# A four-layer graph network on one core: signals of TensorE behind a drain in four edge passes, an fp32 maximum pass in layer 2, and POOL's side work in runs of three

## The chip, the cores and the metric

One core of one Trainium2 chip (trn2) runs the whole program in one launch. The metric is the device time of one execution in microseconds, as the median of several runs. Engines: PE (TensorE, with PEld for its weight loads), DVE (VectorE), ACT (ScalarE), POOL (GpSimd) and SP (SyncE), each with its own instruction stream; they meet only through semaphores.

## The reference: what is computed

Four layers over 3125 nodes of 256 features and 50000 edges. Each layer adds a graph part and then a feed-forward part to x, each of a layer-normalised x:

```
x = x + L0_gnn(ln(x)); x = x + L0_ffn(ln(x))     # degree-normalised sum over edges; 8 experts, 2 per row, and a shared one
x = x + L1_gnn(ln(x)); x = x + L1_ffn(ln(x))     # sum of relu(x[src] + edge_attr); 32 small experts, 1 per row
x = x + L2_gnn(ln(x)); x = x + L2_ffn(ln(x))     # attention with a softmax by source; 16 experts, 2 per row
x = x + L3_gnn(ln(x)); x = x + L3_ffn(ln(x))     # attention of 4 heads with a softmax by target; slice attention
```

The graph part of layer 2 is the one that the change rewrites in part:

```
proj_s, proj_t = feature @ W_s.T, feature @ W_t.T
z = leaky_relu(proj_s[src] + proj_t[dst], 0.2); e = (z @ W_attn.T)[:, 0]
m = segment_max(e, src); e_exp = exp(e - m[src]); alpha = e_exp / segment_sum(e_exp, src)[src]
out = segment_sum(feature[src] * alpha, dst) @ W_fc.T + b_fc
```

## The kernel before, in words

Nodes lie in 25 tiles of 125 rows (T = 25, PT = 125), with 256 features (D). Edges are sorted, once by target and once by source, into 415 tiles of 128 (NTE = 415), so that all edges of a tile belong to one node tile. The program is a chain of stages; a barrier (`meet`, lines 198 to 205) stands between them: every engine raises one semaphore, TensorE, VectorE and ScalarE on a drain, and waits for all five. Within a stage each engine has its own Python loop, and the order of its instructions is that of the loop; a `Mark` is a semaphore with a count (`mark.up` raises it, `mark.n(k)` waits for its k-th rise), a `Ring` the same for DMAs into a ring of buffers.

The edge sums of layers 0 and 1 (`EdgeSum`, from line 938): POOL gathers the 128 rows of tile k by an indirect DMA (line 959) into one of 8 buffers and reuses a buffer when its product is done (`summed`); VectorE makes the one-hot matrix of the tile's targets (978); layer 1 adds the edge attributes (983) and ScalarE takes the relu (1000); TensorE multiplies one-hot by rows in fp32 (1011), which raises `summed`; VectorE adds the product to the accumulator three tiles later (990). An fp32 product is two MATMUL records in the trace. Layer 0 sorts the source side beside it.

The expert stage (`Moe.expert_*`, from line 1345): for each of 56 or 64 tiles POOL gathers rows (1350), TensorE transposes them (1406, 1407), multiplies by the expert's first weights (1420), ScalarE applies the activation (1460), TensorE multiplies by the second (1431), VectorE copies out (1376). Transposes run one tile ahead of the first product in layer 0 and the second product follows three tiles behind the transposes. Beside it POOL does side work (`SideWork`): in layer 0, per tile, three scatters of edge-attribute rows (869) and two of the sort by source (793); POOL's queue holds gather, three, two.

Layer 2's projection (`L2Project`, from line 1940): per node tile both projections are stored by ScalarE (2044), VectorE puts the score term of each into a 257th column (2017, one per projection), and both are split in three bf16 parts by ScalarE and VectorE in turn (2036, 2009). The target side is written to `tabT` by SP (1981); the source side stays on chip. POOL issues three source scatters per product and the rest at the end; when they have landed, SP loads the sorted records (1984) and VectorE unpacks them.

Layer 2's maximum pass (`L2Max`, from line 2130): per edge tile POOL gathers the target side's three bf16 parts from `tabT` (2170) into one of 8 buffers; TensorE sums source and target side in six bf16 products of 257 columns (`split_sum`, lines 2066 and 2068), raising `z`; VectorE takes the score (2185, 2193); ScalarE scales an identity by it (2209); TensorE spreads it over nodes by two products (2237, 2239), raising `field`; VectorE takes the maximum (2190), ScalarE the exponentials (2215). SP also writes the source side's parts to `tabB` (2161) here. The offsets of the source rows come into TensorE's registers 16 tiles at a time (line 211), and tiles of one-hot rows by source come through `Flipped` (2117, 2121).

Layer 3's maximum pass (`L3Max`, from line 2569): POOL gathers (2590), SP keeps the rows in DRAM (2596), ScalarE spreads four scores (2632), VectorE makes two one-hot forms (2608, 2609), TensorE multiplies (2643 in fp32, 2644 in bf16, each of 512 columns), raising `field`, VectorE takes the maximum (2615).

Of the kernel before, what the change touches and what calls it, by code (L numbers as in the profile page):

```python
# [82 lines left out]
class Kit:  # L83


    def __init__(self, nc, ctx, a, out):
# [50 lines left out]
        self.tabT = self.dram("tabT", [N, 386])  # L137
# [800 lines left out]
class EdgeSum:  # L938
# [95 lines left out]
class Moe:  # L1034
# [905 lines left out]
class L2Project(Project):  # L1940


    def __init__(self, K, source):
# [3 lines left out]
        self.ps, self.pt, self.acc = W(T * DP, BF16), W(T * DP, BF16), W(T * D)  # L1947
# [4 lines left out]
        self.raw, self.lo = W(EP, I32), W(EP, I32)  # L1952
        self.bigI, self.identB = W(64, BF16), W(64, BF16)
        self.wat = W(D)
        self.w_end = K.w_at
        self.mats = g(2 * D), g(2 * D)
        self.t_s, self.t_t, self.t_a = K.ticket(), K.ticket(), K.ticket()
        super().__init__(K, 2 * T)
        self.prj = [g(DL) for _ in range(10)]
        self.score, self.less = K.mark(2 * T), [K.mark(2 * T), K.mark(2 * T)]  # L1960
        self.part = [K.mark(2 * T) for _ in range(3)]
        self.got, self.tab = K.dma(), K.ring(4, T)

    def parts(self, t, i):
        return self.prj[2 * (t % 5) + i][0:PT, :], (self.ps, self.pt)[i][0:PT, t * 2 * DP:t * 2 * DP + 3 * DL]
# [8 lines left out]
    def sync(self, s):  # L1974
# [10 lines left out]
        for t in range(T - 4, T):  # L1985
            s.wait_ge(*self.tab.n(t))

    def vector(self, v):
        K, own = self.K, self.K.own_v
        v.tensor_scalar(self.bigI, K.ident, BIG, None, ALU.mult)  # L1990
# [3 lines left out]
        for q, f in ((0, K.wtS), (1, K.wtD)):  # L1994
            v.wait_ge(*own.all)
            v.tensor_scalar(self.Ecol, f[:, :], float(2 * DP), None, ALU.mult).then_inc(*own.up)
            v.wait_ge(*own.all)
            v.tensor_copy(self.wi2[q], self.Ecol).then_inc(*own.up)
        v.memset(self.ps.rearrange("p (t c) -> p t c", c=2 * DP)[0:PT, :, 3 * DL:2 * DP], 0.0)
        v.memset(self.pt.rearrange("p (t c) -> p t c", c=2 * DP)[0:PT, :, 3 * DL:2 * DP], 0.0)  # L2000
        self.stats.vector(v)
        for i in range(T + 6):
            for c, late in ((1, 5), (0, 4)):
                if late <= i < T + late:
                    t = i - late
                    for m in range(2):
                        o, q = self.parts(t, m)
                        v.wait_ge(*self.part[c].n(2 * t + m + 1))
                        v.tensor_tensor(o, o, q[:, c * DL:(c + 1) * DL], ALU.subtract).then_inc(*self.less[c].up)
            if 3 <= i < T + 3:  # L2010
                t = i - 3
                v.wait_ge(*self.stored.n(2 * t + 2))
# [10 lines left out]
        v.tensor_scalar(self.lo, self.raw, 127, None, ALU.bitwise_and).then_inc(*own.up)  # L2023
        v.wait_ge(*own.all)
        v.tensor_scalar(K.locS[:, :], self.lo, -1.0, None, ALU.add)

    def scalar(self, a):
        self.stats.scalar(a)
        for i in range(T + 6):
            for c, late in ((2, 6), (1, 5), (0, 4)):  # L2030
                if late <= i < T + late:
                    t = i - late
                    for m in range(2):
                        o, q = self.parts(t, m)
                        a.wait_ge(*(self.score if c == 0 else self.less[c - 1]).n(2 * t + m + 1))
                        a.activation(q[:, c * DL:(c + 1) * DL], o, ACT.Copy).then_inc(*self.part[c].up)
            if 2 <= i < T + 2:
                t = i - 2
                a.wait_ge(*self.product.n(t + 1))
                if t >= 5:  # L2040
                    a.wait_ge(*self.part[2].n(2 * (t - 4)))
                for m in range(2):
                    o, _ = self.parts(t, m)
                    a.activation(o[:, 0:D], self.K.bank[2 + 2 * m + t % 2][0:PT, 0:D], ACT.Copy).then_inc(*self.stored.up)
# [84 lines left out]

class L2Max:  # L2130


    LF = 4

    def __init__(self, K, proj):
# [3 lines left out]
        self.gb = [g(DP) for _ in range(8)]  # L2139
        self.oh = [g(128) for _ in range(5)]  # L2140
        self.jk = g(D)
        self.dg = [g(128) for _ in range(5)]
        self.no = [g(64, BF16) for _ in range(5)]
        self.ek = [g(128) for _ in range(2)]
        self.flip = Flipped(K, K.rowsS, K.W)
        self.locs = LocRows(K, K.W, ((K.locS, K.rowsS), (K.locD, K.rowsD)))
        self.got = K.ring(8, NTE, "gather")
        self.sources = K.ring(4, T)
        (self.z, self.scored, self.score, self.hole, self.spread, self.field,
         self.top, self.low, self.expo) = (K.mark(NTE) for _ in range(9))  # L2150

    def sync(self, s):

        K, ps = self.K, self.pr.ps
        self.locs.sync(s)
        for g in range(self.flip.n_g):
            self.flip.sync(s, g)
            if g < T:
                if g >= 4:
                    s.wait_ge(*self.sources.n(g - 4))  # L2160
                s.dma_start(K.tabB[g * PT:(g + 1) * PT, 0:DP], ps[0:PT, g * 2 * DP:(g + 1) * 2 * DP].bitcast(F32)).then_inc(*self.sources.up(g))
        for t in range(T - 4, T):
            s.wait_ge(*self.sources.n(t))

    def gpsimd(self, g):
        K = self.K
        for k in range(NTE):
            if k >= 8:
                g.wait_ge(*self.z.n(k - 7))
            g.indirect_dma_start(out=self.gb[k % 8], out_offset=None, in_=K.tabT, in_offset=row_index(K.idxS, k)).then_inc(*self.got.up(k))  # L2170

    def vector(self, v):
        K, pr, LF, flip = self.K, self.pr, self.LF, self.flip
        flip.vector(v, 0)
        flip.vector(v, 1)
        for k in range(NTE + LF):
            if k < NTE:
                if k >= 5:
                    v.wait_ge(*self.field.n(k - 4))
                v.tensor_scalar(self.oh[k % 5], K.iota, K.locS[:, k:k + 1], None, ALU.is_equal)  # L2180
                v.tensor_scalar(self.no[k % 5], K.iota, K.locS[:, k:k + 1], 1.0, ALU.is_equal, ALU.subtract).then_inc(*self.hole.up)
                v.wait_ge(*self.z.n(k + 1))
                if k:
                    v.wait_ge(*self.scored.n(k))
                v.scalar_tensor_tensor(out=self.jk, in0=K.bank[k % 4][:, 0:D], scalar=0.0, in1=pr.wat8, op0=ALU.max, op1=ALU.mult,
# [1246 lines left out]
```

## Time and profile before

| | us |
|---|---|
| median of 3 runs | 5902.36 (5890.96 to 5904.41) |
| the profiled execution's own time | 5892.26 |
| its span, first to last instruction | 5890.5 |
| PE busy in the span | 4523.8 (77%) |
| DVE busy | 3850.5 (65%) |
| POOL busy | 3549.6 (60%) |
| ACT busy | 2186.6 (37%) |

The profile is of one execution. Busy time is that of instructions which occupy the engine; register, semaphore and DMA-issuing instructions are not counted. A share over the whole span is a mean over some 25 stages, so each stage has to be read by itself: a window of the span gives each engine's busy time in it and the clock that TensorE was granted, as a share of 2.4 GHz (0.50 is its lower level, 1.2 GHz). Starts and ends of matmuls overlap, since they are pipelined.

### The profile page before, as it was taken

The page shows a single profiled execution, that of the slowest core. Times are in us where ns is not written, and L with a number is a line of the kernel's source. Part 1 is how long each engine was busy: PE and PEld are TensorE (multiplying, and loading weights), DVE is VectorE, ACT ScalarE, POOL GpSimd, SP SyncE. Part 2 cuts the span into 40 slices and gives each one's busy share as a digit, 9 for nine tenths or more (in the row PEclk, how much of TensorE's full clock was granted, in tenths as well). Part 3 has the DMA queues.
Part 4 walks back from the last instruction along what each step waited for, and adds up shares of the span by engine and source line. Part 5 has one row for each costly group of instructions (what it writes and reads, how often), then busy time and mean ns, then how long its engine had stood idle before and what let it go on. Part 6 is the DMA issues. An engine that isn't in the chain of part 4 may idle for free. (4 is left out here: it accounts for less than half of the span.)

```text
span 5890.5 us, 91947 instructions
## 1 busy us (share of the span) xinstructions
PE 4523.8 (77%) x21663; PEld 2968.6 (50%) x21663; DVE 3850.5 (65%) x14461; ACT 2186.6 (37%) x7603; POOL 3549.6 (60%) x3819
## 2 busy tenths in 40 slices
PE   4668786869977777669588848998596699988858
PEld 3333334758853334334367636665495333356636
DVE  9977643131037775543499998997425599988875
ACT  0000001223323333212455655554143499954431
POOL 3767776677737775575577747775024277756620
PEclk9985667979975667755799989999597799999978
DMA  1043336678747775023177648995474377754400
GB/s 54 26 151 102 105 105 190 218 252 261 248 123 206 208 206 130 22 79 99 47 207 196 185 115 281 292 290 170 132 211 127 94 212 210 212 139 138 141 23 22
DMA packets 526132, 916.93 MB, mean 156 GB/s; under 512 B 100306, under 2 KB 382881, under 8 KB 517169
## 3 DMA queue, kind: packets, MB, share of 16 engines
q0 software_dynamic: 170800, 477.35, 29.0%
q1 hardware_dynamic: 294378, 305.07, 16.7%
q10 hardware_dynamic: 60438, 128.64, 7.1%
q8 instruction: 202, 3.31, 0.2%
q14 instruction: 314, 2.56, 0.1%
HBM read 739.33 MB, written 171.37 MB: 155 GB/s over the span
## 5 line engine op out<-in xcount | busy, mean ns | idle before, releaser
L1011 PE MATMUL bank<-small 128*125 128x256 f32 x1660 | 816.6, 609 | 276.8 <-DVE small L978 174.7
L959 POOL DMA_INDIRECT small<-tabA,idxD x830 | 801.6, 966 | 277.1 <-issue 187.4
L1011 PEld LDWEIGHTS bank<-small 128*125 128x125 f32 x1660 | 367.6, 274 | 724.8 <-DVE small L978 403.4
L1376 DVE COPY small<-bank 128x256 f32<-128x256 f32 x176 | 74.8, 425 | 711.5 <-PE bank L1431 711.5
L2632 ACT ACTIVATE small<-cst,small 128x128 f32<-128x128 f32 x1660 | 523.4, 385 | 12.4 <-DMA small<-tabC,idxD 12.1
L2590 POOL DMA_INDIRECT small<-tabC,idxD x415 | 393.6, 948 | 221.1 <-issue 97.0
L793 POOL DMA_INDIRECT recs<-pkS,rowS x391 | 386.0, 987 | 230.9 <-issue 103.8
L2356 POOL DMA_INDIRECT big<-tabB,idxD x415 | 394.4, 950 | 182.4 <-issue 91.7
L990 DVE TENSOR_TENSOR big<-big,bank 125x256 f32 x830 | 346.7, 418 | 230.2 <-PE bank L1011 219.6
L2170 POOL DMA_INDIRECT small<-tabT,idxS x415 | 397.5, 958 | 143.3 <-issue 88.6
L2643 PE MATMUL bank<-small 128*125 128x512 f32 x830 | 455.2, 630 | 15.1 <-ACT big L2633 8.9
L1420 PE MATMUL bank<-small,big 128*128 128x128 f32 (+1 forms) x3040 | 408.6, 292 | 0.0
L1431 PE MATMUL bank<-big 128*128 (+1 forms) x1520 | 390.8, 403 | 2.4 <-issue 2.4
L1420 PEld LDWEIGHTS bank<-small,big 128*128 128x128 f32 (+1 forms) x3040 | 376.8, 200 | 19.2 <-issue 19.1
L1350 POOL DMA_INDIRECT small<-tabA,small x176 | 168.8, 959 | 343.2 <-PE bank L1407 160.3
L2704 POOL TENSOR_TENSOR small<-small,big 128x256 f32<-128x256 f32 x415 | 249.7, 633 | 163.5 <-ACT big L2766 152.8
L1460 ACT ACTIVATE big<-bank,small 128x128 f32<-128x128 f32 (+1 forms) x760 | 221.5, 368 | 253.4 <-PE bank L1420 252.6
L1431 PEld LDWEIGHTS bank<-big 128*128 128x128 f32 (+1 forms) x1520 | 286.8, 199 | 51.4 <-issue 20.9
L1000 ACT ACTIVATE small<-small 128x256 f32<-128x256 f32 x415 | 172.9, 417 | 372.9 <-DVE small L983 372.9
L2615 DVE TENSOR_REDUCE small<-bank 125x4 f32<-125x512 f32 x415 | 285.6, 688 | 37.2 <-PE bank L2644 14.3
L2066 PE MATMUL bank<-big,small 125*128 x1245 | 212.8, 277 | 112.6 <-DMA big<-tabB,idxD 70.1
L2792 PE MATMUL bank<-small 128*125 128x260 f32 x830 | 294.5, 442 | 1.4 <-ACT small L2756 1.2
(468 smaller groups left out, 11135.5 us busy)
## 6 DMA issues: line engine op xcount, KB each, us to landing
small<-eaS SPq DMA_DIRECT2D x830, 128.0 KB
big<-in_L_w ACTq DMA_DIRECT2D x56, 1024.0 KB
eaS<-small SPq DMA_DIRECT2D x415, 128.0 KB
big<-in_L2f_w ACTq DMA_DIRECT2D x64, 512.0 KB
ytab<-small ACTq DMA_DIRECT2D x176, 128.0 KB
big<-rowsS SPq DMA_DIRECT2D x52, 256.0 KB
small<-rowsD SPq DMA_DIRECT2D x52, 256.0 KB
small<-tabA,idxD POOLq DMA_INDIRECT x830
```

What stands on the lines that cost most here:

```text
L793: g.indirect_dma_start(out=K.recs, out_offset=bass.IndirectOffsetOnAxis(ap=K.rowS[:, c:c + 1], axis=0), in_=K.pkS[:, c:c + 1], in_offset=N ...
L959: g.indirect_dma_start(out=self.gb[k % self.RG], out_offset=None, in_=K.tabA, in_offset=row_index(K.idxD, k)).then_inc(*self.got.up(k))
L990: v.tensor_tensor(rows, rows, K.bank[k % 4][0:PT, 0:D], ALU.add).then_inc(*self.added.up)
L1011: p.matmul(self.K.bank[k % 4][0:PT, 0:D], self.oh[k % self.RO][:, 0:PT], self.gb[k % self.RG], start=True, stop=True).then_inc(*self.summe ...
L1420: m = p.matmul(self.hidden(k, hf)[0:hc, j * 128:j * 128 + 128], w1[:, c * F + f * 128:c * F + f * 128 + hc], xT[:, c, :], start=(c == 0), ...
L1431: m = p.matmul(K.bank[6 + k % 2][:, 0:D], self.hT[k % self.RT][0:hc, f * 128:(f + 1) * 128], K.big[0:hc, bass.ds(where + f * D, D)], start ...
L2170: g.indirect_dma_start(out=self.gb[k % 8], out_offset=None, in_=K.tabT, in_offset=row_index(K.idxS, k)).then_inc(*self.got.up(k))
L2356: g.indirect_dma_start(out=self.gb[k % self.RB], out_offset=None, in_=K.tabB, in_offset=row_index(K.idxD, k)).then_inc(*self.got.up(k))
L2590: g.indirect_dma_start(out=self.gb[k % self.RG], out_offset=None, in_=K.tabC, in_offset=row_index(K.idxD, k)).then_inc(*self.got.up(k))
L2632: a.activation(self.dg[k % 4][:, h * 128:(h + 1) * 128], K.ident, ACT.Copy, scale=gb[:, D + h:D + h + 1])
L2643: p.matmul(b[0:PT, :], self.oh[k % 4][:, 0:PT], self.dg[k % 4], start=True, stop=False)
L2792: p.matmul(K.bank[4 + k % 4][0:PT, 0:AW], self.oh[k % self.RO][:, 0:PT], self.gb[k % self.RG], start=True, stop=True).then_inc(*self.summe ...
```

## The change

1. In `EdgeSum`, `L2Max` and `L3Max` the semaphore of a tile's last product is raised by a drain of TensorE issued behind it.
2. POOL's expert loop of layer 0 waits for two products of earlier tiles and issues its six DMAs in two runs of three.
3. `L2Project` keeps the source side in fp32 on chip, writes the target side to `tabT` in fp32 (257 columns) as soon as its score is there, and writes the source side's bf16 parts to `tabB` in the same stage, through a ring of 6.
4. `L2Max` sums in fp32, two edge tiles in one bank: the target side through an identity product of 512 columns, the source side by one product per tile; score columns, spread, maximum and exponentials go by four tiles; 16 gather buffers in place of 8.
5. `L2Sum` takes its gather buffers from the same place under another name.

```diff
 class EdgeSum: def tensor(self, p):
-            p.matmul(self.K.bank[k % 4][0:PT, 0:D], self.oh[k % self.RO][:, 0:PT], self.gb[k % self.RG], start=True, stop=True).then_inc(*self.summed.up)
+            p.matmul(self.K.bank[k % 4][0:PT, 0:D], self.oh[k % self.RO][:, 0:PT], self.gb[k % self.RG], start=True, stop=True)
+            p.drain().then_inc(*self.summed.up)
...
 class Moe: def expert_gpsimd(self, g):
+            if self.shared and k >= 4:
+                g.wait_ge(*self.e_hid[1].n(k - 3))
             g.indirect_dma_start(out=self.xg[k % self.RX], out_offset=None, in_=K.tabA, in_offset=row_index(self.tix, k)).then_inc(*self.rows_in.up(k))
-            if self.side and k >= 2:
+            if self.shared and k >= 2:
+                self.side.edges.gpsimd(g, 2)
+                if k >= 6:
+                    g.wait_ge(*self.e_y.n(k - 5))
+                self.side.edges.gpsimd(g, 1)
+                self.side.source.gpsimd(g, 2)
+            elif self.side and k >= 2:
                 self.side.gpsimd(g, 1)
...
 class L2Project:
-        for t in range(T):
-            s.wait_ge(*self.part[2].n(2 * t + 2))
-            s.dma_start(K.tabT[t * PT:(t + 1) * PT, :], self.pt[0:PT, t * 2 * DP:(t + 1) * 2 * DP].bitcast(F32)).then_inc(*self.tab.up(t))
-            if t == T - 3:
+        for i in range(T + 3):
+            if i < T:
+                s.wait_ge(*self.score.n(i + 1))
+                s.dma_start(K.tabT[i * PT:(i + 1) * PT, :], self.whole(i, 1)).then_inc(*self.tabT.up(i))
+            if i >= 3:
+                t = i - 3
+                s.wait_ge(*self.part[2].n(2 * t + 1))
+                s.dma_start(K.tabB[t * PT:(t + 1) * PT, 0:DP], self.psB[0:PT, t % self.RS * DP:(t % self.RS + 1) * DP]).then_inc(*self.tabB.up(t))
+            if i == T - 1:
                 self.source.landed(s)
...
+        v.memset(self.psB, 0.0).then_inc(*self.cleared.up)
...
-                for m in range(2):
-                    o, _ = self.parts(t, m)
-                    if t or m:
-                        v.wait_ge(*self.score.n(2 * t + m))
-                    v.scalar_tensor_tensor(out=self.jk2[0:PT, :], in0=o[:, 0:D], scalar=0.2, in1=self.wat[0:PT, :], op0=ALU.mult, op1=ALU.mult,
-                                           accum_out=o[:, D:DL]).then_inc(*self.score.up)
+                if t:
+                    v.wait_ge(*self.score.n(t))
+                v.scalar_tensor_tensor(out=self.jk2[0:PT, :], in0=o[:, 0:D], scalar=0.2, in1=self.wat[0:PT, :], op0=ALU.mult, op1=ALU.mult,
+                                       accum_out=o[:, D:DL]).then_inc(*self.score.up)
...
 class L2Max: def gpsimd(self, g):
+            if k >= self.RB:
+                g.wait_ge(*self.z.n((k - self.RB) // 2 + 1))
+                g.wait_ge(*self.line.n((k - self.RB) // 4 + 1))
+            g.indirect_dma_start(out=self.rows(k)[:, 0, :], out_offset=None, in_=K.tabT, in_offset=row_index(K.idxS, k)).then_inc(*self.got.up(k))
...
+    def lay(self, p, g):
+        K, n = self.K, self.size(g) * 128
+        b = K.bank[self.NZ + g % self.NF]
+        if g >= self.NF:
+            p.wait_ge(*self.expo.n(4 * (g - self.NF) + 4))
+        p.matmul(b[0:PT, 0:n], self.pr.outside[:, 0:PT], self.flip.halves(4 * g, self.size(g)), start=True, stop=False)
+        p.wait_ge(*self.spread.n(g + 1))
+        p.matmul(b[0:PT, 0:n], K.ones[:, 0:PT], self.dg[g % self.RD][:, 0:n], start=False, stop=True)
+        p.drain().then_inc(*self.field.up)
...
+        for q in range(NP):
+            k, n = 2 * q, min(2, NTE - 2 * q)
+            z = K.bank[q % self.NZ]
+            offs = [at.at(k + i) for i in range(n)]
+            p.wait_ge(*flip.ready(k))
+            for i in range(n):
+                p.wait_ge(*self.got.n(k + i))
+            if q >= self.NZ:
+                p.wait_ge(*self.score.n(2 * (q - self.NZ) + 2))
+            p.matmul(z[:, 0:n * D].rearrange("p (t d) -> p t d", d=D), K.ident, self.rows(k, n)[:, :, 0:D], start=True, stop=False)
+            for i in range(n):
+                m = p.matmul(z[:, i * D:(i + 1) * D], flip.at(k + i)[0:PT, :], pr.ps[0:PT, bass.ds(offs[i], D)], start=False, stop=(i == n - 1))
+            p.drain().then_inc(*self.z.up)
+            if (q % 2 == 1 or q == NP - 1) and q // 2 >= self.LF:
+                self.lay(p, q // 2 - self.LF)
...
 class L3Max: def tensor(self, p):
-            p.matmul(b[0:PT, :], self.no[k % 4][:, 0:PT], pr.bigI4, start=False, stop=True).then_inc(*self.field.up)
+            p.matmul(b[0:PT, :], self.no[k % 4][:, 0:PT], pr.bigI4, start=False, stop=True)
+            p.drain().then_inc(*self.field.up)
```

VectorE's part of the new `L2Max`: per tile the score (one accumulating instruction of 256 columns), per four tiles one addition, one product of 512 columns with the identity, one maximum over 512 columns and one negation, per eight tiles one comparison of 1024 columns that gives one-hot rows in fp32 (`FlippedF`). ScalarE's: per four tiles one copy of the score column, per tile one exponential.

## Rows read from the trace of the kernel before

**Rows 1.** Busy time by stretch: length, PE, PEld, DVE, ACT, POOL, clock, DMA, GB/s

```profile
378.40:951.50 573.10, 422.34 (x834) 190.17 (x834) 367.66 (x1090) 0.00 (x0) 433.74 (x445) 0.61 0.40 109
...
1238.30:1690.70 452.40, 419.54 (x2800) 390.67 (x2800) 44.98 (x187) 150.51 (x505) 285.59 (x296) 0.96 0.75 240
...
1768.30:2310.80 542.50, 394.77 (x830) 178.39 (x830) 390.72 (x1245) 172.86 (x415) 402.47 (x415) 0.66 0.71 201
...
2586.40:2754.80 168.40, 157.51 (x448) 84.41 (x448) 31.68 (x137) 41.34 (x112) 107.04 (x110) 0.50 0.40 110
...
2803.80:2938.00 134.20, 72.51 (x250) 47.55 (x250) 68.43 (x238) 69.60 (x226) 81.90 (x81) 0.79 0.16 43
2938.00:3477.10 539.10, 440.40 (x3743) 365.08 (x3743) 498.11 (x2956) 312.37 (x1247) 397.46 (x415) 0.96 0.69 189
...
4661.30:5197.20 535.90, 524.96 (x1245) 180.34 (x1245) 475.90 (x1658) 525.78 (x2075) 393.59 (x415) 0.99 0.76 206
```

**Rows 2.** One line's instructions: gathers of four edge passes, min/median/max ns, first and last start

```profile
L959 POOL DMA_INDIRECT small<-tabA,idxD x415: 942/946/1313, 378.6 to 902.9; - x139
...
  issue: 89.9, 295
...
L959 POOL DMA_INDIRECT small<-tabA,idxD x415: 942/946/1197, 1768.5 to 2296.2; - x139
...
L2170 POOL DMA_INDIRECT small<-tabT,idxS x415: 942/946/1161, 2938.3 to 3465.2; - x139
...
L2590 POOL DMA_INDIRECT small<-tabC,idxD x415: 940/946/1053, 4661.6 to 5187.5; - x139
```

**Rows 3.** Timeline of layer 3's maximum pass: start us, us, engine, line, count

```profile
4901.61 1.09 PE L2643 MATMUL bank<-small 128*125 128x512 f32 x2
...
4902.54 0.38 PE L2644 MATMUL bank<-big,small 128*125 128x512 bf16 x1
...
4902.84 0.29 PEld L2643 LDWEIGHTS bank<-small 128*125 128x125 f32 x2 [0.59 <-issue]
4902.87 1.09 PE L2643 MATMUL bank<-small 128*125 128x512 f32 x2
```

**Rows 4.** Drains of PE's sequencer (barriers): all 28, and the one at 911.8

```profile
L204 PEldq DRAIN  x28: 13/1206/4075, 369.9 to 5827.1; - x28
...
L204 PEldq DRAIN  x1: 1215/1215/1215, 911.8 to 911.8; - x1
```

**Rows 5.** Timeline of layer 0's edge sum: its first and its last products

```profile
381.46 1.19 PE L1011 MATMUL bank<-small 128*125 128x256 f32 x2 [9.73 <-DMA small<-tabA,idxD]
...
911.82 1.19 PE L1011 MATMUL bank<-small 128*125 128x256 f32 x2 [0.56 <-issue]
```

**Rows 6.** PE's sequencer in layer 2's maximum pass: semaphore waits and register loads

```profile
L2236 PEldq EVENT_SEMAPHORE  x411: 51/51/51, 2960.1 to 3476.4; - x137
...
L211 PEldq TENSOR_LOAD <-big x26: 1102/1108/1472, 2941.4 to 3450.1; - x26
```

**Rows 7.** Timeline of layer 0's edge sum where the granted clock is 1.0

```profile
865.74 0.67 PE L1011 MATMUL bank<-small 128*125 128x256 f32 x2 [0.37 <-DVE small L978]
```

**Rows 8.** Timeline of layer 0's expert stage: sixteen fp32 halves of 256 columns

```profile
1405.88 3.62 PE L1431 MATMUL bank<-big 128*128 x16
```

**Rows 9.** Timeline of layer 2's maximum pass: its first products

```profile
2950.84 0.83 PE L2066 MATMUL bank<-big 125*128 x3 [10.81 <-DVE big L2121]
```

**Rows 10.** Timeline of layer 2's projection: two score instructions, and SP's last stores

```profile
2904.20 0.42 DVE L2017 SCALAR_TENSOR_TENSOR big<-small,big 125x256 f32<-125x256 f32 x1
...
2904.66 0.42 DVE L2017 SCALAR_TENSOR_TENSOR big<-small,big 125x256 f32<-125x256 f32 x1
...
2932.32 0.71 SPq L1981 DMA_DIRECT2D tabT<-big  x2
```

**Rows 11.** Layer 0's expert stage: a gather, its tile's transposes, PE's waits for gathers

```profile
1402.16 0.98 POOL L1350 DMA_INDIRECT small<-tabA,small  x1 [0.30 <-issue]
...
1409.34 0.27 PE L1406 MATMUL bank<-cst,small 128*128 128x128 f32 x1
...
  PE bank L1406: 37.4, 8
```

More of the change, by code:

```diff
@@ L2127, in ready, with __init__, sync, vector @@
         return self.made.n(k // self.G + 1)
+NP = (NTE + 1) // 2
+NG = (NTE + 3) // 4
+class FlippedF:
+    G, BUFS = 8, 4
+    def __init__(self, K, table, al):
+        self.K, self.table = K, table
+        self.n_g = EP // self.G
+        self.row = [al(self.G * 64, BF16) for _ in range(2)]
+        self.ohT = [al(self.G * 128) for _ in range(self.BUFS)]
+        self.row_in, self.made = K.ring(2, self.n_g), K.mark(self.n_g)
+    def sync(self, s, g):
+        if g >= 2:
+            s.wait_ge(*self.made.n(g - 1))
+        row = self.table[g * self.G:(g + 1) * self.G, :].rearrange("k e -> (k e)")
+        s.dma_start(self.row[g % 2], row.unsqueeze(0).broadcast_to([128, self.G * 128])).then_inc(*self.row_in.up(g))
+    def vector(self, v, g):
+        v.wait_ge(*self.row_in.n(g))
+        v.tensor_scalar(self.ohT[g % self.BUFS], self.row[g % 2], self.K.lane[:, 0:1], None, ALU.is_equal).then_inc(*self.made.up)
+    def at(self, k, n=1):
+        return self.ohT[k // self.G % self.BUFS][:, k % self.G * 128:(k % self.G + n) * 128]
+    def halves(self, k, n):
+        return self.at(k, n).bitcast(BF16).rearrange("p (e two) -> p e two", two=2)[:, :, 1]
+    def ready(self, k):
+        return self.made.n(k // self.G + 1)
 class L2Max:
-    LF = 4
+    NZ, NF, RB, RD, LF, LR, LE = 4, 4, 16, 4, 2, 3, 4
     def __init__(self, K, proj):
@@ L2138, in __init__, with size, rows @@
         K.w_at, K.g_at = proj.w_end, 0
[L2139 to L2143, printed above, removed]
-        self.ek = [g(128) for _ in range(2)]
[L2145 to L2150, printed above, removed]
+        self.gb = proj.acc[:, 0:self.RB * DL]
+        self.jk = [g(D) for _ in range(2)]
+        self.dg = [g(512) for _ in range(self.RD)]
+        self.ek = [g(128) for _ in range(2)]
+        self.lin = g(EP)
+        self.locs = LocRows(K, g, ((K.locS, K.rowsS), (K.locD, K.rowsD)))
+        self.flip = FlippedF(K, K.rowsS, K.W)
+        self.got = K.ring(self.RB, NTE, "gather")
+        self.z = K.mark(NP)
+        self.score, self.expo = K.mark(NTE), K.mark(NTE)
+        self.line, self.whole, self.spread, self.field, self.top, self.low = (K.mark(NG) for _ in range(6))
+    def size(self, g):
+        return min(4, NTE - 4 * g)
+    def rows(self, k, n=1):
+        return self.gb[:, k % self.RB * DL:(k % self.RB + n) * DL].rearrange("p (t c) -> p t c", c=DL)
     def sync(self, s):
-        K, ps = self.K, self.pr.ps
         self.locs.sync(s)
@@ L2157, in sync @@
             self.flip.sync(s, g)
[L2158 to L2163, printed above, removed]
     def gpsimd(self, g):
@@ new lines, in vector @@
+        for k in range(NTE):
+            v.wait_ge(*self.z.n(k // 2 + 1))
+            if k >= 2:
+                v.wait_ge(*self.score.n(k - 1))
+            v.scalar_tensor_tensor(out=self.jk[k % 2], in0=K.bank[k // 2 % self.NZ][:, k % 2 * D:(k % 2 + 1) * D], scalar=0.0, in1=pr.wat8,
+                                   op0=ALU.max, op1=ALU.mult, accum_out=pr.Ecol[:, k:k + 1]).then_inc(*self.score.up)
+            if k % 4 == 3 or k == NTE - 1:
+                g = k // 4
+                n = self.size(g)
+                four = slice(4 * g, 4 * g + n)
+                v.wait_ge(*self.line.n(g + 1))
+                v.wait_ge(*self.score.n(k + 1))
+                v.tensor_tensor(pr.Ecol[:, four], pr.Ecol[:, four], self.lin[:, four], ALU.add).then_inc(*self.whole.up)
+                if g >= self.LR:
+                    self.highest(v, g - self.LR)
+                if g >= self.RD:
+                    v.wait_ge(*self.field.n(g - self.RD + 1))
+                v.wait_ge(*self.whole.n(g + 1))
+                v.tensor_tensor(self.dg[g % self.RD][:, 0:n * 128].rearrange("p (t e) -> p t e", e=128), K.ident.unsqueeze(1).broadcast_to([128, n, 128]),
+                                pr.Ecol[:, four].unsqueeze(2).broadcast_to([128, n, 128]), ALU.mult).then_inc(*self.spread.up)
+                if g >= self.LR:
+                    self.lowered(v, g - self.LR)
+            if k % flip.G == 0 and k // flip.G + 2 < flip.n_g:
+                g = k // flip.G + 2
+                if g >= flip.BUFS:
+                    v.wait_ge(*self.field.n(2 * (g - flip.BUFS) + 2))
+                flip.vector(v, g)
@@ L2242 @@
+        for g in range(NG - self.LF, NG):
+            self.lay(p, g)
 class L2Combine:
```

174 lines of the change are left out of this document (86 added, 88 removed).

## The prediction

> **What bounds the kernel now.** I read the stages first, in the view of busy time by stretch [rows 1]: each row has its length, then PE, PEld, DVE, ACT and POOL busy (with instructions), the granted clock of TensorE, the DMA share and GB/s. Its seven stretches are the stages that the change touches: the edge sums of layers 0 and 1 (573.1 and 542.5 us), the expert stages of those layers (452.4 and 168.4), L2's projection (134.2), L2's maximum pass (539.1) and L3's maximum pass (535.9).
>
> Then the gathers. Each edge pass is 415 indirect DMAs on POOL, a median of 946 ns each with 0.30 us idle before nearly every one (89.9 us over 295), and first and last start give 1.266, 1.275, 1.273 and 1.270 us per tile [rows 2]. 0.946 + 0.30 is 1.25, so in all four passes POOL sets the pace within 2%, and the other engines fit under it. The reader is to see how little room that leaves: a faster PE, DVE or ACT can give back some 0.02 x 415, or 8 us, in a pass, while an engine that comes to need over 1.27 us per tile takes the pace over in full. PE is the one to watch.
>
> **What a drain does to PE.** Now PE's sequencer runs ahead of the array: in L3's pass the next tile's first product starts at 4902.87 while the bf16 product that began at 4902.54 runs for 0.38, to 4902.92 [rows 3]. A drain lies behind every phase now, and the profile has 28 of them: 13 ns where PE was idle, a median of 1206 ns, and the one at 911.8 took 1215 ns [rows 4] beside last products that begin at 911.82 and take 1.19 us [rows 5]. So a drain is issued early, stays until the last product is out, and ends some 0.05 us after it. Behind it come a semaphore instruction (51 ns at the least [rows 6]), the weight load and, 0.03 us after that starts, the product (4902.84 and 4902.87 [rows 3]). Call the turnaround 0.05 + 0.05 + 0.05 = 0.15 us, from the end of one burst to the first product of the next. No row shows an instruction queued right behind a drain, so the bounds are 0.05 (next weights already in) and 0.25 (two more semaphore instructions); I take 0.15, as the waits in front of a tile are still there. What the drain takes away is overlap, and this decides the sum.
>
> **The change part by part.**
>
> L3's maximum pass. The products of a tile are two halves of the fp32 one and the bf16 one: starts at 4901.61 and 4902.54, the last 0.38 long, so 0.93 + 0.38 = 1.31 from first start to last end [rows 3]. With 0.15 it is 1.46 us per tile against POOL's 1.27: PE becomes the bound. 415 x 1.46 = 606, with 6 for head and tail 612, against 535.9: **+76 us** (bounds of the turnaround: +34 and +118).
>
> The edge sums. At the lower clock level (1.2 GHz) a tile's two fp32 halves take 1.19 us [rows 5], at 2.4 GHz 0.67 [rows 7]. With the turnaround 1.34 and 0.82. The mean granted clock is 0.61 and 0.66 in these stages [rows 1], so PE is mostly at the lower level, and there 1.34 exceeds POOL's 1.27. Whether the clock then goes up decides. Layer 1's expert stage says no: PE is busy 157.5 of 168.4 us there, in bursts that wait for one another, and the clock is 0.50 throughout [rows 1]. A drained PE is of that kind, so I take the lower level for the whole pass: layer 0 starts at 381.46 [rows 5], + 415 x 1.34 = 556 gives 937.5, where it now ends at 913.0: **+24 us**. Layer 1, 5 us after its first gather at 1768.5 [rows 2], ends at 2329.5 in place of the stage's 2310.8: **+19 us**. The work behind it (30 edge rows on POOL in layer 0, the layer's output on DVE) shifts with it. Bounds for the two: 0, if the clock goes up, and 43 + 830 x 0.10 = +126 at a turnaround of 0.25.
>
> The Trainium skill, TensorE: Matmul & The Clock Gate, section "HAM oscillation — how this bites in real kernels", ties the throttle to gaps in which PE idles; a PE that never waits for another engine would then get 2.4 GHz and the two edge sums would cost nothing. Layer 1's expert stage at 0.50 speaks against reading it that way here.
>
> L2's maximum pass. Removed: DVE's two one-hot rows and ACT's scaled identity per tile, and six bf16 products of 257 columns per tile. New on PE, per pair of tiles: one fp32 product of 512 columns (0.93 from its first to the next start [rows 3]) and two of 256 columns, four halves. Sixteen such halves take 3.62 us [rows 8]; less 0.38 for the last one's full length that is 0.216 a step, so 3 x 0.216 + 0.38 = 1.03 to the end. A drain closes it: 0.93 + 1.03 + 0.15 + 0.05 (four waits stand in front) = 2.16. Per four tiles, the bf16 and fp32 products of 512 columns that lay out the field, the same three instructions as an L3 tile: 1.46 with their drain. Every 16 tiles a load of 16 row offsets into PE's registers, 1.108 us [rows 6], now hidden because the sequencer is ahead, then exposed behind a drain. Sum for 16 tiles: 8 x 2.16 + 4 x 1.46 + 1.11 = 24.2, or 1.51 per tile; x 415 = 628. First products still come 12.8 us into the stage (2950.84 [rows 9]; the chain of transposes, row tables and broadcasts stays), and some 4 us follow the last. 645 against 539.1: **+106 us** (12 turnarounds in 16 tiles: bounds +75 and +137, and +46 if the register load stays hidden). DVE, busy 498 of 539 us now [rows 1], gets less per tile and stays below PE; ACT too. The deeper ring of 16 gathers fills, then POOL waits for PE.
>
> If the drains cost nothing, PE needs 8 x (0.93 + 4 x 0.216) + 4 x 1.1 = 18.8 per 16 tiles, or 1.17, POOL keeps the pace, and some 10 us of waits for z behind the first eight gathers go.
>
> L2's projection. The period of its loop holds two accumulating DVE instructions 0.46 us apart (2904.20, 2904.66 [rows 10]), between ACT's stores and the next normalisation; one goes, 22 periods shorten, and the source scatters that are released by each product end as much earlier: **-10 us**. SP now issues two stores per tile and three behind the scatters in place of two (0.71 for two [rows 10]): +0.4. The larger clearing on DVE lies in its wait for the weights' vector. Bounds -12 and 0, if POOL's scatters (three per product) set the pace.
>
> The expert stage of layer 0. POOL issues the same six DMAs per tile in the same order, with two waits added: behind the first is the tile's gather with two edge rows, behind the second one edge row and two source rows. Both name products of tiles four and six back; POOL issues the gather of tile 22 at 1402.16, one tile ahead of its transposes at 1409.34 [rows 11], when those are long done. Where edge rows run out, POOL runs less far ahead, to no effect on PE: 0 (bounds -3 and +3, the stalls that PE has there for gathers, 37.4 us in 8 [rows 11], are of POOL's own pace). L2Sum's buffers only move: 0.
>
> Sum: 76 + 24 + 19 + 106 - 10 = +215. The profiled execution took 5892.3 us (span 5890.5), 10 us below the median of 5902.4, as the other runs spread over 14 us; 5892 + 215 = **6107**, rounded to 6110.
>
> **The rivals.**
>
> A. The clock goes up in the edge sums. PE, late, works without waiting for others and gets 2.4 GHz; at 0.82 a tile POOL keeps the pace there. For it: the clock does toggle in these stages. Against: layer 1's expert stage [rows 1]. 6110 - 43 = 6067.
>
> B. Faster: the drain doesn't hold PE's queue. If the next tile's weights and product are taken up behind a waiting drain, the overlap of rows 3 stays, PE needs 1.17 in L2's pass and under 1.27 in the others, and what is left is the projection's 10 us and about 10 of L2's waits: 5892 - 20 = 5872. It decides from the point where PE stays under 1.27 per tile. For it: 13 ns at the least [rows 4]; that minimum, though, is of an idle PE. Against: the 1215 ns at 911.8 [rows 4]. The Trainium skill, VectorE: DVE Perf Modes, section "The DRAIN you can't avoid", has a DRAIN of about 12 ns on all five engines in a kernel's frame, by which drains would be free; the median of 1206 ns here speaks against it. The Trainium skill, Perfetto Trace Analysis, section "Sequencer-only Instruction (DRAIN, etc)", has the sequencer fetch the next instruction only once such a one is over; no row here shows that.
>
> C. Slower still, with turnarounds of 0.25: 42 more in L3's pass, 31 in L2's, 83 in the edge sums, 6266.
>
> **How the numbers follow.** The forecast 0.57, A 0.23, B 0.14, C 0.06. The forecast's own range is 6063 to 6157 (turnaround 0.12 to 0.18, which is 0.03 x 1556 bursts to either side), A's 6035 to 6100. Leaving out B and C, 0.20, and a little room above, the range is 6035 to 6165. About 0.3%, 18 us, is what a measurement of this kernel can tell from no change. B lies 20 to 30 below the two times of before, so of its 0.14 I give 0.09 to faster and 0.05 to same; the rest, 0.86, is slower.
>
> **What the profile will show.** Right: in L2's and L3's maximum passes the gathers' idle time grows beyond 0.30 and is ended by PE or by what waits for PE; L3's first products of two tiles lie some 1.46 apart, L2's stage is near 645 long, the edge sums' clock is near 0.50 and their stages some 20 longer; the projection is 10 shorter. Wrong: gathers still 1.25 apart in the maximum passes (B), or edge sums of unchanged length at a higher clock (A).

## The result, and the profile after

The changed kernel takes 6393.1 us (median of 8 runs, 6371.3 to 6406.7), the kernel before 5894.0 (8 runs): a ratio of 1.084, 95% interval 1.082 to 1.086, slower by 499 us where 215 were forecast. The sign and most of the mechanism were right, but two sizes were not, and one of them (135 us of it) belongs to a thing that the prediction took for granted.

The stages first, in the view of busy time by stretch of the changed kernel, columns as in [rows 1] (length, PE, PEld, DVE, ACT and POOL busy, granted clock, DMA share, GB/s). They are layer 0's and layer 1's edge sums, L2's projection, maximum pass and sum, and L3's maximum pass:

```profile
380.20:1017.40 637.20, 493.90 (x834) 206.44 (x834) 370.60 (x1090) 0.00 (x0) 431.22 (x445) 0.50 0.36 99
1833.00:2430.90 597.90, 493.65 (x832) 205.86 (x832) 395.39 (x1245) 172.69 (x415) 426.33 (x416) 0.50 0.67 183
2921.50:3051.90 130.40, 61.94 (x250) 42.14 (x250) 58.66 (x189) 69.43 (x226) 81.56 (x81) 0.85 0.24 69
3051.90:3839.90 788.00, 601.18 (x1566) 291.84 (x1566) 348.36 (x1299) 169.10 (x939) 426.04 (x415) 0.89 0.34 88
3902.30:4449.90 547.60, 477.48 (x3320) 370.45 (x3320) 470.26 (x2127) 288.61 (x830) 395.88 (x415) 0.97 0.88 276
5035.50:5684.30 648.80, 546.59 (x1245) 179.33 (x1245) 480.59 (x1658) 568.44 (x2075) 392.13 (x415) 0.99 0.60 170
```

And L2's sum in the kernel before, for which the prediction had shown no row:

```profile
3539.50:4074.00 534.50, 482.35 (x3320) 358.05 (x3320) 479.23 (x2127) 288.55 (x830) 394.44 (x415) 0.99 0.89 283
```

| stage | before | after | difference | forecast |
|---|---|---|---|---|
| layer 0 edge sum and output | 573.1 | 637.2 | +64 | +24 |
| layer 1 edge sum | 542.5 | 597.9 | +55 | +19 |
| L2 projection | 134.2 | 130.4 | -4 | -10 |
| L2 maximum pass | 539.1 | 788.0 | +249 | +106 |
| L2 sum | 534.5 | 547.6 | +13 | 0 |
| L3 maximum pass | 535.9 | 648.8 | +113 | +76 |

These add up to +490; the spans differ by 6375.0 - 5890.5 = 484.5, so nothing of size lies elsewhere. The clock of both edge sums is 0.50.

Now the drain. POOL's gathers wait for it where they had 0.30 us of their own before [rows 2]: in layer 0's edge sum 346 of 415, in layer 1's 180, and in L2's pass 112 times for 231 us. In L3's pass it is ScalarE that waits for the drain, 404 times. The view is that of one line's instructions: the gathers L959 in layer 0, then L2248, then L3's drain L2751 with one of those who wait for it:

```profile
L959 POOL DMA_INDIRECT small<-tabA,idxD x415: 940/944/1302, 380.4 to 967.9; - x139
its engine sat idle before it (us, times) until:
  PEq L1012: 170.6, 346
...
L2248 POOL DMA_INDIRECT big<-tabT,idxS x415: 940/946/1492, 3052.1 to 3803.5; - x139
its engine sat idle before it (us, times) until:
  PEq L2341: 231.1, 112
...
L2751 PEldq DRAIN  x415: 1161/1312/2468, 5040.2 to 5682.9; - x139
...
  ACT small L2738: 72.3, 404
```

What a drain costs PE is read from PE's timeline, where the number in brackets is PE's idle time ahead of a product. Layer 0's edge sum, L3's pass, and L2's pass:

```profile
600.41 1.19 PE L1011 MATMUL bank<-small 128*125 128x256 f32 x2 [0.23 <-issue]
601.83 1.19 PE L1011 MATMUL bank<-small 128*125 128x256 f32 x2 [0.23 <-issue]
...
5301.24 1.09 PE L2749 MATMUL bank<-small 128*125 128x512 f32 x2 [0.23 <-ACT big L2739]
5302.17 0.38 PE L2750 MATMUL bank<-big,small 128*125 128x512 bf16 x1
5302.78 1.09 PE L2749 MATMUL bank<-small 128*125 128x512 f32 x2 [0.23 <-ACT big L2739]
...
3402.01 0.43 PE L2319 MATMUL bank<-big 128*125 128x512 bf16 x1
3402.28 1.02 PE L2321 MATMUL bank<-small,cst 128*125 128x512 f32 x2
3403.64 1.10 PE L2338 MATMUL bank<-big,cst 128*128 128x512 f32 x2 [0.33 <-issue]
3404.57 1.03 PE L2340 MATMUL bank<-big 125*128 x4
3405.93 1.10 PE L2338 MATMUL bank<-big,cst 128*128 128x512 f32 x2 [0.34 <-issue]
3406.86 1.03 PE L2340 MATMUL bank<-big 125*128 x4
3407.97 0.43 PE L2319 MATMUL bank<-big 128*125 128x512 bf16 x1
```

The reader is to see three turnarounds. Behind the drain of L2's pairs the next product comes 3407.97 - (3406.86 + 1.03) = 0.08 us after the last one's end where no wait stands in front of it as an instruction of its own; 0.23 where one does (L2748, L1010); 0.33 to 0.34 where two do (L2335 and L2337). L3's tiles are 1.54 apart (5301.24, 5302.78), the edge sums' 1.42. The turnarounds that the prediction priced are all there, at 0.23 and 0.33 in place of 0.15 and 0.20. The waits are instructions of PE's sequencer, of 51 ns each:

```profile
L1010 PEldq EVENT_SEMAPHORE  x69: 51/51/51, 600.3 to 699.0; - x69
...
L2748 PEldq EVENT_SEMAPHORE  x411: 51/51/51, 5049.1 to 5682.7; - x137
...
L2335 PEldq EVENT_SEMAPHORE  x187: 51/51/51, 3103.3 to 3798.5; - x187
...
L2337 PEldq EVENT_SEMAPHORE  x187: 51/51/51, 3103.4 to 3798.6; - x187
```

By the records of layer 0's product at 601.83, the drain ends 0.02 us behind the product ahead of it, the wait begins 0.10 after that, takes 0.05, and the product follows 0.06 behind the wait: 0.23 together.

That leaves most of L2's excess. A pair takes 2.29 (3403.64 to 3405.93); a pair with a field behind it 2.04 + 1.63 = 3.67 (3405.93 to 3407.97, and 3402.01 to 3403.64 for the field of the four tiles ahead). That is 5.96 per four tiles (5.78 were forecast), and 25.0 for 16 with a register load of 1.1; the gathers show (3803.5 - 3052.1) / 414 x 16 = 29.0, and their first tiles went unhindered. One instruction made the difference. The register loads of 16 row offsets in L2's pass, then in L2's sum, and in L2's sum before (there, as in [rows 6], 1.1 us):

```profile
L211 PEldq TENSOR_LOAD <-big x26: 3797/3802/4647, 3055.2 to 3804.5; - x26
...
L211 PEldq TENSOR_LOAD <-big x26: 3797/3813/3906, 3902.4 to 4422.1; - x26
```

```profile
L211 PEldq TENSOR_LOAD <-big x26: 1102/1107/1119, 3539.6 to 4045.4; - x26
```

The load takes 3.80 us in place of 1.11, in a stage with drains and in one without. And behind the drain it stalls PE, which then loses its clock: the timeline of PE around one load, and four stretches, of which the second holds the end of that load and the fourth the end of the next (columns as above, the clock is the third number from the end):

```profile
3325.09 1.02 PE L2321 MATMUL bank<-small,cst 128*125 128x512 f32 x2
3330.30 2.05 PE L2338 MATMUL bank<-big,cst 128*128 128x512 f32 x2 [4.19 <-issue]
3332.14 1.58 PE L2340 MATMUL bank<-big 125*128 x4
```

```profile
3305.90:3329.80 23.90, 17.88 (x52) 8.53 (x51) 11.97 (x45) 6.41 (x36) 14.65 (x15) 1.00 0.39 109
3329.80:3333.20 3.40, 2.90 (x5) 1.72 (x6) 0.00 (x0) 0.00 (x0) 0.00 (x0) 0.51 0.00 0
3333.20:3357.10 23.90, 19.42 (x57) 9.21 (x55) 13.31 (x50) 5.58 (x32) 16.84 (x16) 1.00 0.39 105
3357.10:3364.00 6.90, 4.14 (x7) 2.27 (x8) 0.70 (x3) 0.83 (x6) 0.47 (x1) 0.51 0.07 19
```

PE idles for 4.19 us, the granted clock falls to 0.51, the lower level, and the same two fp32 halves take 2.05 in place of 1.10.

### The profile page after: what moved, and what is told of

Its sections match the earlier page's. It is cut to its first block and busy times, and to the rows that moved or that the text cites. A ratio compares the mean times of both kernels' runs of the same rounds, so it can differ in the third digit from the quotient of the medians.

```text
span 6375.0 us, 86185 instructions
## 1 busy us (share of the span) xinstructions
PE 4855.6 (76%) x19486; PEld 2939.7 (46%) x19486; DVE 3693.8 (58%) x12753; ACT 2084.8 (33%) x7292; POOL 3600.3 (56%) x3819
## 5 line engine op out<-in xcount | busy, mean ns | idle before, releaser
L1011 PE MATMUL bank<-small 128*125 128x256 f32 x1660 | 986.0, 697 | 227.8 <-ACT small L1000 109.1
L959 POOL DMA_INDIRECT small<-tabA,idxD x830 | 822.5, 991 | 373.8 <-PEq L1012 258.6
L1011 PEld LDWEIGHTS bank<-small 128*125 128x125 f32 x1660 | 411.2, 309 | 801.7 <-DVE small L978 736.7
L2248 POOL DMA_INDIRECT big<-tabT,idxS x415 | 426.0, 1027 | 339.0 <-PEq L2341 231.1
L2268 DVE SCALAR_TENSOR_TENSOR small<-bank,big 128x256 f32<-128x256 f32 x415 | 163.3, 422 | 414.4 <-PEq L2341 414.4
L2338 PE MATMUL bank<-big,cst 128*128 128x512 f32 x416 | 265.2, 723 | 174.9 <-issue 166.0
L2311 ACT ACTIVATE small<-bank,big 125x128 f32<-125x128 f32 x415 | 146.9, 367 | 591.6 <-DVE big L2258 591.6
```

Of the source, the lines that this page charges most:

```text
L959: g.indirect_dma_start(out=self.gb[k % self.RG], out_offset=None, in_=K.tabA, in_offset=row_index(K.idxD, k)).then_inc(*self.got.up(k))
L2248: g.indirect_dma_start(out=self.rows(k)[:, 0, :], out_offset=None, in_=K.tabT, in_offset=row_index(K.idxS, k)).then_inc(*self.got.up(k))
```

## The experiments

The theory after this reading has two parts: the drain's **turnaround** (0.08 us and some 0.1 to 0.15 for each wait that is an instruction of its own behind it), and the **address** of the offset tables. The change gave layer 2's tables a new place: `ps` went from 9650 words to 6400 and 1328 of `pad`, so the tables begin at word 23778 of their buffer where they began at 25700. 25700 is a multiple of four words (16 bytes), 23778 is not.

**The tables on a multiple of four words.**

```diff
+        self.skip = W(2)
         self.wi2 = [W(EP, I32), W(EP, I32)]
+        self.skip2 = W(2)
```

> The changed kernel with two words of free space ahead of layer 2's two offset tables and two behind them, so that the tables begin at word 23780 of their buffer in place of 23778, a multiple of four words, and all that lies behind them moves by four words. Theory (address): a 16-value register load costs 3.80 us where its table begins off a multiple of four words, 1.11 where it begins on one. Then the 26 loads of L2's maximum pass and the 26 of L2's sum show 1.11 us; the pass loses 26 x 2.7 = 70 us, or up to 26 x 4.4 = 116 if the clock no longer falls around the loads, from 794 to between 678 and 724; L2's sum gets 14 us shorter. Total 6263 to 6309. Rival (queue): the loads are long because of what the engine's queue does since the change; then they stay at 3.80 and the total stays at 6393 +-20.

6258.4 us, ratio 1.062 (1.060 to 1.064): 134.7 less than the changed kernel, 5 us beyond the low end of what was expected; the pass is 13 us below its own low end of 678. The loads of L2's pass and sum, and the pass:

```profile
L211 PEldq TENSOR_LOAD <-big x26: 1102/1107/1700, 3068.6 to 3700.2; - x26
...
L211 PEldq TENSOR_LOAD <-big x26: 1102/1106/1122, 3792.2 to 4298.7; - x26
```

```profile
3065.50:3730.30 664.80, 545.38 (x1566) 265.85 (x1565) 346.89 (x1299) 169.11 (x939) 429.44 (x415) 0.99 0.40 104
```

Two words moved, and the pass is 123 us shorter (788.0 to 664.8); 26 x 2.7 = 70 of it is the loads. The rest goes with the clock, which is 0.99 over the whole pass in place of 0.89: PE's busy time for the same 1566 records falls from 601.18 to 545.38, by 56 us. The rival, that PE's queue makes the loads long, falls: the drains are all still there.

**The kernel before, its tables moved off.** The same edit in the kernel before (25702).

> The kernel before with the same two-word space ahead of the two offset tables, so that they begin at word 25702 in place of 25700, off a multiple of four words; nothing else differs. Theory (address): the 52 loads on TensorE in L2's maximum pass and sum go from 1.11 to 3.80 us; the sum gets 13 to 18 us longer, as in the changed kernel; the maximum pass between 0 (hidden in TensorE's slack) and 70 longer; total 5907 to 5985. Rival (queue): loads stay at 1.11 and the total at 5894 +-15.

5935.8 us, ratio 1.007 (1.005 to 1.009), 52 loads at a median of 3808 ns. The address alone slows a kernel without drains by some 40 us, of which the pass (557.8) and the sum (550.8) show 35. That is 0.7 us of the 2.7 that each load is longer. I take it that PE's sequencer runs ahead there and hides most of a load; behind the drain it hid none (4.19 us idle).

**A stage that the change does not touch.** In the kernel before, loads of 3.4 us and more stood in one stage already, layer 1's experts (lines of ACT, DVE and PE). Counted from the allocations, its tables begin at word 523 (2 x 32 + 32 + 32 + 256 + 3 x 25 + 64); those of layers 0 and 2 at 516 and 532.

```diff
+        if E == 32:
+            self.skip = g(1)
         self.wi1, self.wi2, self.wiB, self.tix = g(64, I32), g(64, I32), g(64, I32), g(64, I32)
+        if E == 32:
+            self.skip2 = g(3)
```

> The kernel before, with the offset tables of layer 1's experts moved by one word, so that they begin on a multiple of four words (what lies behind them moves by four). The change does not touch this stage; its twelve loads took 3.45 to 4.24 us before, on three engines. Theory (address): they take 1.0 to 1.6; the tiles of the stage go by 2.81 us as TensorE's work sets it, so only the first loads are on the path and the stage goes from 168.4 to between 162 and 166. Rival (something else of that stage makes the loads long): they stay above 3.4.

The loads in the kernel before, then in this one:

```profile
L211 ACTq TENSOR_LOAD <-small x4: 3452/3466/3636, 2586.4 to 2714.1; - x4
L211 DVEq TENSOR_LOAD <-small x4: 3628/4040/4244, 2586.5 to 2723.7; - x4
L211 PEldq TENSOR_LOAD <-small x4: 3812/3958/4011, 2597.4 to 2730.8; - x4
```

```profile
L211 ACTq TENSOR_LOAD <-small x4: 1018/1022/1207, 2598.5 to 2723.9; - x4
L211 DVEq TENSOR_LOAD <-small x4: 1097/1312/1576, 2598.6 to 2733.5; - x4
L211 PEldq TENSOR_LOAD <-small x4: 1102/1106/1106, 2609.5 to 2740.6; - x4
```

All twelve fall to a third, on three engines. The stage went from 168.4 to 167.0, 1.4 us less where 2 to 6 were expected; why is not shown. One run, 5896.9 us.

**Signals back on the products.** In all four passes, for example:

```diff
-            p.matmul(..., start=True, stop=True)
-            p.drain().then_inc(*self.summed.up)
+            p.matmul(..., start=True, stop=True).then_inc(*self.summed.up)
```

> The changed kernel with the signals of the four edge passes back on the products, without a drain; the rest of the change stays. Theory (drain holds the queue): both edge sums and L3's maximum pass go back to their lengths of before (573, 542 and 536 us, each within 6); L2's maximum pass comes near POOL's pace of 1.27 per tile, 540 to 590, with the 3.80 us loads partly hidden; the projection's 10 us stay; total 5890 to 5950. Rival (something else in the change, such as the moved buffers or the runs of three, slows the passes): total above 6100.

5923.5 us, ratio 1.005 (1.004 to 1.007). The edge sums' stages are 575.9 and 544.2, L3's pass 535.9, as before; L2's pass is 556. So the drains cost what the moved buffers and the runs of three don't.

**The drains alone in the kernel before**, once in the edge sums, once in L3's pass.

> The kernel before, with the drain behind the product in the two edge sums alone. Theory (turnaround of 0.23 us, clock at its lower level): 1.42 us per tile, layer 0's stage 573 to 637 and layer 1's 543 to 597, the granted clock 0.50 to 0.55 in both, total 5893 + 118 = 6011 (+-12). Rival (the clock rises, 0.82 per tile, POOL keeps the pace): total within 20 of 5893. Rival (the edge sums became slower through something else of the change): total within 20 of 5893 too, with the clock as before.

6008.9 us, ratio 1.019 (1.017 to 1.020), some 111 us by the medians:

```profile
375.70:1015.50 639.80, 493.59 (x834) 206.07 (x834) 372.66 (x1095) 0.00 (x0) 431.58 (x445) 0.50 0.36 98
1838.10:2436.00 597.90, 493.24 (x832) 205.37 (x832) 395.39 (x1245) 172.65 (x415) 424.59 (x416) 0.50 0.66 183
```

> The kernel before, with the drain in L3's maximum pass alone. Theory (turnaround 0.23 us): 1.54 us per tile, the pass 536 to 649, total 5893 + 113 = 6006 (+-12). Rival (turnaround 0.15, the rest of the 113 us from elsewhere): 612, total 5969.

6015.0 us, ratio 1.019 (1.018 to 1.021), some 117 us by the medians; the pass is 648.6, 113 longer. Both as expected; 612 for the pass, at 0.15, is ruled out.

**The waits ahead of the drain.** All drains stay, but the waits of tile k + 1 are issued before the drain of tile k, in the edge sums and in L3's pass:

```diff
+            if k + 1 < NTE:
+                ready(k + 1)
             p.drain().then_inc(*self.field.up)
```

> The changed kernel, but in the edge sums and in L3's maximum pass TensorE's waits for tile k + 1 stand ahead of the drain of tile k and not behind it; all drains stay. Theory (what follows the drain makes the turnaround: some 0.10 us to the first instruction behind it, and each wait that is an instruction of its own as much again): with none of them behind the drain the turnaround falls from 0.23 to 0.08; edge sums 1.19 + 0.08 = 1.27 per tile, 55 to 62 us less each, the maximum pass 1.31 + 0.08 = 1.39, 62 less; total 6393 - 180 = 6213 (+-15). Rival (the 0.23 is the drain's own time): the three passes and the total of 6393 stay.

6243.1 us, ratio 1.058 (1.056 to 1.060): 150 us less than the changed kernel, where 180 were expected. L3's pass on PE's timeline:

```profile
5200.68 0.38 PE L2756 MATMUL bank<-big,small 128*125 128x512 bf16 x1
5201.14 1.12 PE L2755 MATMUL bank<-small 128*125 128x512 f32 x2
5202.10 0.38 PE L2756 MATMUL bank<-big,small 128*125 128x512 bf16 x1
5202.56 1.12 PE L2755 MATMUL bank<-small 128*125 128x512 f32 x2
```

5201.14 - (5200.68 + 0.38) = 0.08: the turnaround is as expected, and two thirds of it had been waits. What the expectation missed is 0.03 us per tile: the two halves of the fp32 product now take 1.12, not 1.09. By the records the first half begins 0.01 us behind the start of its weight load, where it began 0.03 behind it, and the second half comes no earlier; so a tile is 1.42, 0.12 less than before the edit, and the pass 593 us. The edge sums give 1.29 per tile and stages of 589 and 549.

**No drains, tables aligned**, the two edits together, to find the new pass's own bound.

> Both edits together: no drains in the four passes and layer 2's offset tables on a multiple of four words. Theory: L2's maximum pass at POOL's pace, 525 to 540 us; L2's sum as before (533 to 535); the projection 10 us shorter than before; total 5865 to 5890, a little faster than the kernel before. Rival (the new maximum pass has a bound of its own beside the drains and the loads): the pass stays above 560 and the total above 5905.

5920.3 us, ratio 1.004 (1.003 to 1.006), with the pass at 561.9: the rival was right. (Without drains the short loads do not shorten the pass, which was 556 with the long ones.) POOL sets the pace in that pass (its waits are 0.30 us of its own), but its gathers are slower:

```profile
L2249 POOL DMA_INDIRECT big<-tabT,idxS x415 | 420.3, 1013 | 139.0 <-issue 107.8 <-PE bank L2340 14.0 <-SPq L202 12.9
```

A mean of 1013 ns, where the 415 gathers of before took 397.46 / 415 = 0.958 us [rows 1]. VectorE's product of scores and identity (512 columns per four tiles) was the suspect; the next experiment gives it to ScalarE:

```diff
-                v.tensor_tensor(self.dg[g % self.RD][:, 0:n * 128]..., K.ident..., pr.Ecol[:, four]..., ALU.mult).then_inc(*self.spread.up)
...
+                for i in range(self.size(w)):
+                    m = a.activation(self.dg[w % self.RD][:, 128 * i:128 * i + 128], K.ident, ACT.Copy, scale=pr.Ecol[:, 4 * w + i:4 * w + i + 1])
+                m.then_inc(*self.spread.up)
```

> The version without drains and with the offset tables on a multiple of four words (5920), but the products of score and identity (VectorE, 512 columns per four tiles) are made by ScalarE, four scaled copies of 128 columns. In the 5920 version POOL's gathers in L2's maximum pass take a mean of 1.014 us in place of 0.957, and the long ones lie beside VectorE's instructions. Theory (that product on VectorE holds POOL's gathers): the mean falls to 0.96 to 0.98, the pass from 562 to about 540 to 548, total 5897 to 5908. Rival (the long gathers come from other instructions or from the memory): the mean stays above 1.0 and the total within 8 of 5920.

5902.8 us, ratio 1.001 (0.999 to 1.002); the pass is 542.6, and

```profile
L2249 POOL DMA_INDIRECT big<-tabT,idxS x415 | 400.0, 964 | 139.2 <-issue 103.6 <-PE bank L2343 18.3 <-SPq L202 13.1
```

So VectorE's product had held POOL's gathers for some 20 us in all: gathers of more than 1.05 us fell from 73 to 23, and 40 of the 73 had run beside that product. The Trainium skill, SBUF — State Buffer, section "SBUF: two separate sides", has a port that VectorE and GpSimd share and that an instruction of VectorE with two inputs in SBUF holds for its whole length against a GpSimd instruction that reads there. That product has two such inputs, and the trace agrees in the times (1013 to 964 ns), while the port itself shows in no trace here.

**POOL's runs of three alone**, in the kernel before.

> The kernel before with POOL's two runs of three in the expert stage of layer 0 (two waits more, the same six DMAs), and nothing else of the change. Theory: no time, ratio 1.000 within 0.002; the stage of one profile lies in 450 to 477, where it was 452 to 476 in profiles with the loop of before too. Rival (the waits hold the gathers): the ratio above 1.002.

Ratio 1.001 (1.000 to 1.002), the stage 464.5, as it also is in the run above that leaves POOL's loop as it was and moves layer 1's tables: no effect that can be told from none, as forecast.

**All of it together**, the last version of L2's pass and aligned tables in both places.

> All that was found put together: the changed kernel without drains in the edge passes, its offset tables and those of layer 1's experts on multiples of four words, the products of score and identity on ScalarE. Theory: the version without the last edit came to 5903 against 5898 of before; 3 to 6 us less, 5894 to 5902, the same as before within what can be measured.

5901.8 us, ratio 1.001 (0.999 to 1.002). No version was found that beats the kernel before.

## Why the prediction was right and wrong

**What held.** POOL's pace as the bound of before, and PE taking it over once a drain closes each burst: in the edge sums and L2's pass the gathers wait for PE's drain, in L3's pass ScalarE does, and the stages grow by 415 x (1.42 - 1.27) = 62 us in each edge sum and 415 x (1.54 - 1.27) = 112 in L3's pass, against 64, 55 and 113 measured. In L3's pass PE had as little room as POOL before the change: its tiles lay 1.26 apart [rows 3] and it was busy for 524.96 of 535.9 us [rows 1]. Rival B, that the drain does not hold the queue, falls with the two experiments in which the drain is the only edit (+111 and +117 us). The Trainium skill's rule in Perfetto Trace Analysis, "Sequencer-only Instruction (DRAIN, etc)", that the next instruction is taken up once such a one is over, fits the trace here: no product starts less than 0.08 us behind the one ahead of a drain.

**Right by luck in part: the clock.** It is 0.50 in both edge sums, as forecast, but not for the reason given. "A drained PE is of that kind" does not hold: L3's pass is drained too and has 0.99, and so has L2's once its loads are short. What puts the edge sums at the lower level stays open. Rival A had it go up, which the two stages (0.50, +64 and +55 us) rule out. By the Trainium skill, TensorE: Matmul & The Clock Gate, section "HAM oscillation — how this bites in real kernels", read as the prediction read it, the edge sums would have been free; the trace does not bear that out.

**The step that failed first: the price of the register load.** The prediction costed "every 16 tiles a load of 16 row offsets into PE's registers, 1.108 us" from the row of the pass as it was [rows 6], and costed L2's sum at nothing because its "buffers only move". Moving them was the cost: 3.80 us a load, 123 us in the pass and 13 in the sum, 135 in the total by experiment. The trace of before held the warning, in the same line L211: four loads on each of three engines at 3.4 to 4.2 us in layer 1's experts, beside 1.0 to 1.6 in the other stages. Two prices for one form of instruction ask for what differs between them, and the diff changed just that for layer 2.

**The step that failed second: the turnaround was mis-sized.** 0.15 was taken from bounds of 0.05 and 0.25; it measured 0.08, 0.23 and 0.33, by the number of wait instructions behind the drain. Of its three terms of 0.05, the semaphore instruction and the start of the product measured 0.05 and 0.06. The drain's end behind the last product, which [rows 4] and [rows 5] had not shown (911.8 + 1.215 and 911.82 + 1.19 are the same time within their rounding), measured 0.02. What had no term is the 0.10 from the drain's end to the wait behind it. So "the waits in front of a tile" were priced too low: the first costs 0.15, a second some 0.10. At 0.08 more, 1245 tiles of the edge sums and L3's pass are 100 us of the miss, and L2's pass, with its loads short, some 20 more (664.8 against 645). Rival C, at 0.25 everywhere, had the right size of it and 0.06 of the chance: 6266, against 6258 measured where the tables are aligned.

**Smaller terms.** The projection gave 4 us, not 10. Its products come 3.96 us apart in place of 4.53, and the last one lies 12 us earlier in the stage. POOL's 81 scatters, now nearly without a gap, end only 4 us earlier, so POOL sets the end, as the bound of 0 had allowed. What L2's new pass would give without drains was put at some 10 us; it is 23 slower than before, by POOL's gathers, and some 3 slower with ScalarE's help. The runs of three cost nothing. The miss of 284 us in the total is then 135 for the address, some 120 for the turnaround and 6 for the projection; 23 is left: 14 in the edge sums and L3's pass, and 9 by which the difference of the medians (499) exceeds that of the stages (490).

## What to carry to other kernels

A drain behind each burst turns an engine that runs ahead into one that starts afresh each time, and the price grows with the wait instructions behind it: count those that stand there, and issue them ahead of the drain if it has to stay. A buffer that moves is an edit: where a table is read into registers, keep its place on a multiple of four words. When one form of instruction has two durations in a trace, find out why before you use either.

## What was not expected of the hardware

- A 16-value register load takes 1.0 to 1.8 us from a table that begins on a multiple of four words of its buffer and 3.4 to 4.65 from one that begins two or three words off, on PE, DVE and ACT alike; in all runs none lies between. One word off, and other sizes of load, were not tried.
- The same longer load costs little where PE's sequencer runs ahead (35 us by stages for 52 loads in the kernel before) and more than itself where a drain stands in front: in L2's pass of the changed kernel 123 us for 26, 53 beyond their own 2.7 us each, as the granted clock falls to 0.51 at a load and PE's products then take longer (56 us of busy time in the pass).
